# Perceiver block with a routed feed-forward layer: the 64 leftover rows of Wd in both partition halves

## The chip, the cores and the metric

One NeuronCore of a Trainium2 chip runs the whole kernel in one launch. The metric is the device time of one execution in microseconds (us). The engines are named as in the profile: PE (TensorE matmuls), PEld (TensorE weight loads), DVE (VectorE), ACT (ScalarE), POOL (GpSimd) and SP (SyncE, which only issues DMA transfers here).

## The reference, cut to what matters

Input x has 16 x 64 = 1024 tokens of 512 values. Three steps each add to x: cross attention to a context of 256 rows per batch element, self attention with 16 heads, and a feed-forward layer. The change touches only the feed-forward layer:

```
w, sel = _routing(x, gate_w)           # 4 of 32 experts for each token
cw_large = zeros((T, 32)).at[rows, sel].add(w)
cw_small = zeros((T, 16)).at[rows, sel // 2].add(w)
large = _moe(x, Wg, Wu, Wd, cw_large)      # inner width 192
small = _moe(x, cWg, cWu, cWd, cw_small)   # inner width 128, one for each pair of experts
return large + 0.05 * small
# _moe: silu(x @ Wg) * (x @ Wu) * weight of the token, then @ Wd
```

All of it is float32. For one expert Wg and Wu are 512 x 192 and Wd is 192 x 512; 192 rows are one full set of 128 partitions and 64 leftover rows.

## The kernel before, in words

**Stages.** Up to about 290 us the kernel runs both attentions, tile by tile of 128 tokens, and finds for each token its four experts. POOL scatters (token, weight) entries into a list for each expert in DRAM (line 570). Then come the 32 experts, one after the other, and last an overflow block for experts that got more than 208 tokens, whose number is found at run time. A plain copy of the accumulated rows to the output ends it.

**One expert.** POOL gathers up to 208 token rows by the list (line 595). PE transposes them (lines 883 and 884, `turn_rows`). Precision is kept by parts: each operand is split into a high part, rounded to the matmul's input format (fp32r), and a low part, which is the rest. ACT makes the high part by a copy, DVE the low part by a subtraction (line 1405). A product is three matmuls: high with high, low with high, high with low. `gate_up` (line 910) does this for Wg, Wu and the pair's small weights: 60 matmuls of 208 columns. ACT and DVE apply silu and the product and split the result into `aT`. `down` (line 934) multiplies `aT` by Wd and by the small cWd: a block of 128 tokens takes eight matmuls of 512 columns, and a second block is done only where the expert has more than 128 tokens. DVE and ACT scale the result by the tokens' weights (`y_out`), and POOL adds the rows to an accumulator in DRAM (line 607).

**The leftover 64 rows.** `aT[0][:, 1, :]` holds for these 64 rows the low part of the activations in partitions 0 to 63 and the high part in 64 to 127. Wd's leftover rows come by DMA into partitions 64 to 127 of `raw_d[:, 1, :]` only (line 443); partitions 0 to 63 there are cleared once (line 1369). ACT makes the high part of Wd in three copies (lines 1093 to 1095): the first 128 rows, the leftover rows in place, and the leftover rows again into partitions 0 to 63. So one matmul of 128 rows gives low times high plus high times high; the last product, high times low, uses partitions 64 to 127 alone, 64 rows. DVE's subtraction for Wd covers the whole tile already (`d_lo`, line 1432).

**What sets the order.** Each engine runs its own program, written out by hand, and waits on semaphores.

- PE, in step x: `turn_rows(x+1)`, `gate_up(x)`, `down(x-1)`.
- ACT, in step x: high parts of rows and of Wg/Wu for x+1, silu for x, `d_hi(x)`, `a_hi(x)`, `y_out(x-1)`. DVE follows in the same order with the low parts.
- SP, in step x: the list of x+3 (after the transposes of x-1), Wg/Wu of x+2 (after their low part of x), Wd of x+1 (after Wd's low part of x-1), then the second copy of the list of x. The raw tiles are double buffered, and SP takes one thing after the other.
- POOL, in step x: the gather for x+3, then the adds of x-1, which wait for `y_out(x-1)` and for the adds before them to have landed.
- Before the first expert SP loads Wg/Wu and the small weights of expert 0, waits for `pads_zero` (DVE's memsets, line 1376), and then loads Wd of expert 0, its small counterpart and Wg/Wu of expert 1, ahead of its wait for the finished lists (line 469).
- The overflow block reads `raw_d[0][:, 1, :]` as it is (line 968), against activations whose partitions 0 to 63 are zero there; its weights are awaited as seven transfers (line 957).

Of the kernel before, what the change touches and what calls it, by code (L numbers as in the profile page):

```python
# [23 lines left out]
P = 128  # L24
CREDIT = 2
DMA = 16
# [22 lines left out]
def perceiver_moe(nc, x, ctx_in, mask, w_q, w_k, w_v, w_o, gate_w, Wg, Wu, Wd, cWg, cWu, cWd, out):  # L49
# [11 lines left out]
    F2 = FI - P  # L61
# [24 lines left out]
    with ExitStack() as stack:  # L86
        def sb(name, shape, dt=F32):
            return stack.enter_context(nc.sbuf_tensor(name, shape, dt))
# [4 lines left out]
        def flat(t):  # L93
            return t[:, :, :].rearrange("p a b -> p (a b)")
# [122 lines left out]
        raw_d = [flat(wT["wv"])[:, n * 2 * D:(n + 1) * 2 * D].rearrange("p (k d) -> p k d", k=2) for n in range(2)]  # L217
# [4 lines left out]
        dn = [[sb(f"dn_{part}{n}", [P, 2, D], F32R) for part in ("hi", "lo")] for n in range(2)]  # L222
# [16 lines left out]
        d_loaded = [sem("d_loaded0"), sem("d_loaded1")]  # L239
# [6 lines left out]
        pads_zero = sem("pads_zero")  # L246
# [18 lines left out]
        sv = {n: sem(n) for n in sc_names}  # L265
# [105 lines left out]
        def _(sp):  # L371
# [68 lines left out]
            def load_d(x, dst, q):  # L440
                w = Wd[bass.ds(x, 1)].rearrange("o i d -> (o i) d")
                sp.dma_start(dst[:, 0, :], w[FI - P:FI, :]).then_inc(q, DMA)
                sp.dma_start(dst[P - F2:P, 1, :], w[0:F2, :]).then_inc(q, DMA)

            def load_c(x, q):
                for s, w in ((0, cWg), (1, cWu)):
# [15 lines left out]
            sp.wait_ge(sig["o_done"], T + CREDIT)  # L462
            load_gu(0, raw_gu[0], gu_loaded[0])
            load_c(0, c_loaded)
            sp.wait_ge(pads_zero, 1)
            load_d(0, raw_d[0], d_loaded[0])
            load_cd(0, cd_loaded)
            load_gu(1, raw_gu[1], gu_loaded[1])
# [200 lines left out]
        def _(pe):  # L669
# [254 lines left out]
            def down_block(x, blk):  # L924
                a, w, cw = aT[x.par], dn[x.par], cdn[x.pair_par]
                pe.wait_ge(sg[f"y{blk}_done"], x.e + CREDIT)
                tokens, half = slice(blk * P, (blk + 1) * P), slice(F2, P)


                terms = [(a[pa][:, 0, tokens], w[pw][:, 0, :]) for pa, pw in PARTS]  # L930
                terms += [(a[0][:, 1, tokens], w[0][:, 1, :]), (a[0][half, 1, tokens], w[1][half, 1, :])]
                terms += [(a[pa][:, 2, tokens], cw[pw][:, :]) for pa, pw in PARTS]
                for n, (lhsT, rhs) in enumerate(terms):
                    last = nc.tensor.matmul(y_bank[blk][:, :], lhsT, rhs, start=(n == 0), stop=(n == len(terms) - 1))  # L934
                return last
# [15 lines left out]
            def block_c(k):  # L951
                pe.wait_ge(sv["c_gathered"], (k + 1) * DMA)
                for c in range(NC):
                    last = nc.tensor.transpose(tp[0][:, c * P:(c + 1) * P], xg[0][:, 0, c::NC], ident[:, :])
                last.then_inc(sv["c_xT_full"], 1)
                pe.wait_ge(sv["c_xT_done"], k + 1)
                pe.wait_ge(sv["c_w_loaded"], (k + 1) * (7 * DMA))
                for j in range(3):
                    for s in range(1 if j == 1 else 2):
                        for c in range(NC):  # L960
                            o = 2 * P if j else s * P
                            lhsT = raw_gu[0][:, c, o:o + P] if j < 2 else raw_c[:, s, c, :]
                            last = nc.tensor.matmul(g_bank[j][:, s * P:(s + 1) * P], lhsT, xn1T[:, c, :],
                                                    start=(c == 0), stop=(c == NC - 1))
                last.then_inc(sv["c_gu_done"], 1)
                pe.wait_ge(sv["c_mul_done"], k + 1)
                for j in range(3):
                    rhs = raw_d[0][:, j, :] if j < 2 else raw_cd
                    last = nc.tensor.matmul(y_bank[0][:, :], act_a[:, j, 0:P], rhs, start=(j == 0), stop=(j == 2))
                last.then_inc(sv["c_y_full"], 1)  # L970
# [4 lines left out]
        def _(act):  # L975
            for n in "xexp_done qT_done vsb_done sexp0_done sexp1_done lexp_done".split():
                act.sem_inc(sig[n], CREDIT)
            copy = nc.scalar.copy
# [108 lines left out]
                nc.scalar.activation(act_g[:, 2, :], g_bank[2][:, 0:CAP], ACT.Silu).then_inc(sg["silu_done"], 1)  # L1087

            def d_hi(x):
                act.wait_ge(d_loaded[x.par], (x.half + 1) * (2 * DMA))  # L1090
                act.wait_ge(sg["y0_full"], x.e - 1 + CREDIT)
                act.wait_ge(sg["y1_full"], x.e - 1 + CREDIT)
                copy(dn[x.par][0][:, 0, :], raw_d[x.par][:, 0, :])  # L1093
                copy(dn[x.par][0][F2:P, 1, :], raw_d[x.par][F2:P, 1, :])  # L1094
                last = copy(dn[x.par][0][0:F2, 1, :], raw_d[x.par][F2:P, 1, :])  # L1095
                if x.first_of_pair:
                    act.wait_ge(cd_loaded, (x.half + 1) * DMA)
                    last = copy(cdn[x.pair_par][0][:, :], raw_cd)  # L1098
                last.then_inc(sg["dhi_done"], 1)
# [38 lines left out]
        def _(dve):  # L1138
            v = nc.vector
# [4 lines left out]
            class Chain:  # L1144

                base, k = 0, 0
# [218 lines left out]
                dve.sem_inc(sg[n], c * CREDIT)  # L1365

            dve.wait_ge(sig["o_done"], T + CREDIT)
            for n in range(2):
                v.memset(raw_d[n][0:P - F2, 1, :], 0.0)
            v.memset(act_a[0:P - F2, 1, :], 0.0)  # L1370
            for n in range(2):
                for part in range(2):

                    last = v.tensor_copy(aT[n][part][:, :, CAP:2 * P], chunks(zrow[:, 0:3 * (2 * P - CAP)], 2 * P - CAP))
# [136 lines left out]
```

## Time and profile before

| | |
|---|---|
| runs of the kernel before | 696.96, 699.85 and 1514.28 us; median 699.85 |
| profiled execution | span 694.5 us from first to last instruction; the page gives no other total of it |
| PE busy | 602.8 us (87%) |
| PEld busy | 497.2 us (72%) |
| DVE busy | 424.4 us (61%) |
| ACT busy | 304.7 us (44%) |
| POOL busy | 257.4 us (37%) |
| DMA | 103.25 MB, mean 149 GB/s |
| chain that ended last | PE 46% of the span, DMA 4%; by line: 910 29%, 934 14%, 883 3% |

The busy shares are means over stages with different limits: PE stands idle in parts of the attention stage and around 290 us, and has no idle slice from 320 us to 640. A matmul's end is modelled and matmuls are pipelined, so the distance between the starts of two matmuls says more than the duration of one. "Idle before" is the time in which the engine had nothing running just ahead of an instruction, with what ended it.

### The profile page before, as it was taken

How to read it: one execution, taken by the hardware profiler on the slowest of the kernel's cores; microseconds unless marked ns; L12 is line 12 of the kernel's file. 1: busy time of each engine (PE TensorE's matmuls, PEld its weight loads, DVE VectorE, ACT ScalarE, POOL GpSimd, SP SyncE). 2: the span in 40 equal slices, each digit the busy share in tenths (PEclk: the TensorE clock that was granted, in tenths of full speed). 3: DMA queues.
4: the chain of work that ended last, by engine and by line, in shares of the span. 5: the costliest groups of instructions: out<-in, count | busy, mean ns of one | idle time of the engine just before them, and what ended most of it. 6: DMA issues, size and time to landing. Idle time of an engine off the chain costs nothing.

```text
span 694.5 us, 14534 instructions
## 1 busy us (share of the span) xinstructions
PE 602.8 (87%) x5118; PEld 497.2 (72%) x5119; DVE 424.4 (61%) x839; ACT 304.7 (44%) x528; POOL 257.4 (37%) x212
## 2 busy tenths in 40 slices
PE   4899898898989874059999999999999999999870
PEld 3678585765848562059898989889988998989750
DVE  2655856657585664827765665576757876668410
ACT  2332231312213120138665566566665776656410
POOL 5000112030302202332755544545566575473430
PEclk9999999999999997559999999999999999999996
DMA  8603031230301003375889878977998899985555
GB/s 312 229 2 110 1 109 32 77 90 18 108 0 46 15 17 104 90 208 172 211 224 243 199 183 215 212 193 171 263 242 211 222 226 232 249 215 130 127 92 144
DMA packets 92553, 103.25 MB, mean 149 GB/s; under 512 B 25776, under 2 KB 59568, under 8 KB 92496
## 3 DMA queue, kind: packets, MB, share of 16 engines
q1 hardware_dynamic: 78640, 74.03, 36.3%
q0 software_dynamic: 13888, 28.88, 20.5%
q8 instruction: 16, 0.26, 0.2%
q14 instruction: 9, 0.07, 0.0%
HBM read 83.43 MB, written 21.55 MB: 151 GB/s over the span
## 4 chain that ended last, share of the span: by engine, by line
PE 46%; DMA 4%; issue 2%; POOL 2%; ACT 1%; DVE 1%; SPq 0%; POOLq 0%; DVEq 0%; ACTq 0%
PE pair L910 17%; PE bank L934 14%; PE bank L910 12%; PE tpair L883 3%; DMA ctx_sb<-xn_scratch,idx 2%; DMA x_scratch<-ctx_sb,back 1%; PE tpair L884 1%; POOL x_scratch L607 1%; POOL ctx_sb L595 1%; DMA idx_c<-list_scratch 0%; ACT ctx_sb L1109 0%; ACT dn_hi L1095 0%; ACT dn_hi L1094 0%; ACT dn_hi L1093 0%; DVE aT_lo L1405 0%
## 5 line engine op out<-in xcount | busy, mean ns | idle before, releaser
L607 POOL DMA_INDIRECT x_scratch<-ctx_sb,back x64 | 129.4, 2021 | 141.0 <-issue 74.0
L595 POOL DMA_INDIRECT ctx_sb<-xn_scratch,idx x64 | 71.1, 1111 | 39.2 <-issue 24.7
L519 POOL TENSOR_TENSOR rstd<-vare,neghalf 128x1 f32<-128x1 f32 x24 | 13.6, 565 | 189.1 <-DVE vare L1158 188.8
L910 PE MATMUL bank<-xT_hi,gu_hi 128*128 128x208 f32 x256 | 72.9, 285 | 0.0
L910 PE MATMUL bank<-xT_lo,gu_hi 128*128 128x208 f32 x256 | 71.3, 279 | 0.0
L910 PE MATMUL bank<-xT_hi,gu_lo 128*128 128x208 f32 x256 | 70.8, 277 | 0.0
L910 PE MATMUL pair<-xT_lo,cgu_hi 128*128 128x208 f32 x256 | 70.6, 276 | 0.0
L910 PE MATMUL pair<-xT_hi,cgu_lo 128*128 128x208 f32 x256 | 70.1, 274 | 0.0
L910 PE MATMUL pair<-xT_hi,cgu_hi 128*128 128x208 f32 x256 | 69.9, 273 | 0.0
L1405 DVE TENSOR_TENSOR dn_lo<-wvT,dn_hi 128x1024 fp32r<-128x1024 f32 x32 | 39.2, 1225 | 50.0 <-ACT cdn_hi L1098 32.4
L883 PE MATMUL tpair<-ident,ctx_sb 128*128 128x128 f32 x128 | 33.2, 320 | 26.9 <-DMA ctx_sb<-xn_scratch,idx 26.9
L1065 ACT CAST xT_hi<-tpair 128x832 fp32r<-128x832 f32 x32 | 27.2, 849 | 54.2 <-PE tpair L884 54.2
L910 PEld LDWEIGHTS bank<-xT_hi,gu_hi 128*128 128x128 f32 x256 | 50.3, 197 | 0.0
L910 PEld LDWEIGHTS bank<-xT_hi,gu_lo 128*128 128x128 f32 x256 | 50.0, 195 | 0.0
L910 PEld LDWEIGHTS bank<-xT_lo,gu_hi 128*128 128x128 f32 x256 | 49.9, 195 | 0.0
L910 PEld LDWEIGHTS pair<-xT_hi,cgu_hi 128*128 128x128 f32 x256 | 49.2, 192 | 0.0
L910 PEld LDWEIGHTS pair<-xT_hi,cgu_lo 128*128 128x128 f32 x256 | 49.2, 192 | 0.0
L910 PEld LDWEIGHTS pair<-xT_lo,cgu_hi 128*128 128x128 f32 x256 | 49.2, 192 | 0.0
L883 PEld LDWEIGHTS tpair<-ident,ctx_sb 128*128 128x128 f32 x128 | 26.7, 208 | 29.3 <-issue 24.7
L570 POOL DMA_INDIRECT list_scratch<-entry,slot x32 | 32.3, 1009 | 40.4 <-DVE slot L1292 30.7
L1087 ACT ACTIVATE probs_buf<-pair 128x208 f32<-128x208 f32 x32 | 11.0, 345 | 80.0 <-PE pair L910 80.0
L1405 DVE TENSOR_TENSOR xT_lo<-tpair,xT_hi 128x832 fp32r<-128x832 f32 x32 | 32.6, 1020 | 21.1 <-ACT xT_hi L1065 20.5
(221 smaller groups left out, 1590.4 us busy)
## 6 DMA issues: line engine op xcount, KB each, us to landing
wvT<-in_L_ffn_Wd_dram SPq DMA_DIRECT2D x33, 256.0 KB, 4.8
ctx_sb<-in_ctx_dram SPq DMA_DIRECT2D x8, 1024.0 KB, 5.2
wqT<-in_L_ffn_Wg_dram SPq DMA_DIRECT2D x17, 384.0 KB, 5.1
wqT<-in_L_ffn_Wu_dram SPq DMA_DIRECT2D x17, 384.0 KB, 6.6
wkT<-in_L_ffn_Wg_dram SPq DMA_DIRECT2D x16, 384.0 KB, 4.2
wkT<-in_L_ffn_Wu_dram SPq DMA_DIRECT2D x16, 384.0 KB, 6.0
woT<-in_L_ffn_cWg_dram SPq DMA_DIRECT2D x17, 256.0 KB, 6.1
woT<-in_L_ffn_cWu_dram SPq DMA_DIRECT2D x17, 256.0 KB, 8.0
```

The source lines that it names most:

```text
L519: nc.gpsimd.tensor_tensor(rstd[:, col:col + 1], vare[:, col:col + 1], neghalf[:, :], ALU.pow).then_inc(sig[f"{n}_rstd"], 1)
L570: nc.gpsimd.indirect_dma_start(list_dram, bass.IndirectOffsetOnAxis(ap=slot[:, x.par, k:k + 1], axis=0), entry[:, x.par, k, :], None).then ...
L595: return nc.gpsimd.indirect_dma_start(dst, None, xn_dram, bass.IndirectOffsetOnAxis(ap=at, axis=0))
L607: return nc.gpsimd.indirect_dma_start(acc_dram, bass.IndirectOffsetOnAxis(ap=at, axis=0), src, None, compute_op=ALU.add)
L883: nc.tensor.transpose(tp[c // 2][:, o:o + P], xg[x.par][:, 0, c::NC], ident[:, :])
L884: last = nc.tensor.transpose(tp[c // 2][:, o + P:o + CAP], xg[x.par][0:CAP2, 1, c::NC], ident[0:CAP2, 0:CAP2])
L910: last = nc.tensor.matmul(dst, lhsT(pw, c), xs[px][:, c, :], start=(c == 0 and n == 0), stop=(c == NC - 1 and n == 2))
L934: last = nc.tensor.matmul(y_bank[blk][:, :], lhsT, rhs, start=(n == 0), stop=(n == len(terms) - 1))
L1065: copy(xT[x.par][0][:, :, :].rearrange("p (a c) n -> p a (c n)", a=2), tpair[:, :, 0:2 * CAP]).then_inc(sg["xhi_done"], 1)
L1087: nc.scalar.activation(act_g[:, 2, :], g_bank[2][:, 0:CAP], ACT.Silu).then_inc(sg["silu_done"], 1)
L1405: return v.tensor_tensor(dst_of(parts[1]), src, plain(dst_of(parts[0])), ALU.subtract)
```

## The change

Wd's leftover rows are loaded twice, once into each partition half, by two transfers in place of one. The memsets of that half and SP's wait for them go. ACT makes Wd's high part in one copy of 128 x 1024. The high-times-low matmul takes all 128 rows: low plus high activations times the low part of Wd, so that the product of the two low parts, which was left out, is now in the sum. Three counts of awaited transfers follow.

```diff
@@ -440,7 +440,8 @@
             def load_d(x, dst, q):
                 w = Wd[bass.ds(x, 1)].rearrange("o i d -> (o i) d")
                 sp.dma_start(dst[:, 0, :], w[FI - P:FI, :]).then_inc(q, DMA)
-                sp.dma_start(dst[P - F2:P, 1, :], w[0:F2, :]).then_inc(q, DMA)
+                for half in range(2):
+                    sp.dma_start(dst[half * F2:(half + 1) * F2, 1, :], w[0:F2, :]).then_inc(q, DMA)
 
             def load_c(x, q):
                 for s, w in ((0, cWg), (1, cWu)):
@@ -462,7 +463,6 @@
             sp.wait_ge(sig["o_done"], T + CREDIT)
             load_gu(0, raw_gu[0], gu_loaded[0])
             load_c(0, c_loaded)
-            sp.wait_ge(pads_zero, 1)
             load_d(0, raw_d[0], d_loaded[0])
             load_cd(0, cd_loaded)
             load_gu(1, raw_gu[1], gu_loaded[1])
@@ -924,11 +924,11 @@
             def down_block(x, blk):
                 a, w, cw = aT[x.par], dn[x.par], cdn[x.pair_par]
                 pe.wait_ge(sg[f"y{blk}_done"], x.e + CREDIT)
-                tokens, half = slice(blk * P, (blk + 1) * P), slice(F2, P)
+                tokens = slice(blk * P, (blk + 1) * P)
 
 
                 terms = [(a[pa][:, 0, tokens], w[pw][:, 0, :]) for pa, pw in PARTS]
-                terms += [(a[0][:, 1, tokens], w[0][:, 1, :]), (a[0][half, 1, tokens], w[1][half, 1, :])]
+                terms += [(a[0][:, 1, tokens], w[part][:, 1, :]) for part in range(2)]
                 terms += [(a[pa][:, 2, tokens], cw[pw][:, :]) for pa, pw in PARTS]
                 for n, (lhsT, rhs) in enumerate(terms):
                     last = nc.tensor.matmul(y_bank[blk][:, :], lhsT, rhs, start=(n == 0), stop=(n == len(terms) - 1))
@@ -954,7 +954,7 @@
                     last = nc.tensor.transpose(tp[0][:, c * P:(c + 1) * P], xg[0][:, 0, c::NC], ident[:, :])
                 last.then_inc(sv["c_xT_full"], 1)
                 pe.wait_ge(sv["c_xT_done"], k + 1)
-                pe.wait_ge(sv["c_w_loaded"], (k + 1) * (7 * DMA))
+                pe.wait_ge(sv["c_w_loaded"], (k + 1) * (8 * DMA))
                 for j in range(3):
                     for s in range(1 if j == 1 else 2):
                         for c in range(NC):
@@ -1087,12 +1087,10 @@
                 nc.scalar.activation(act_g[:, 2, :], g_bank[2][:, 0:CAP], ACT.Silu).then_inc(sg["silu_done"], 1)
 
             def d_hi(x):
-                act.wait_ge(d_loaded[x.par], (x.half + 1) * (2 * DMA))
+                act.wait_ge(d_loaded[x.par], (x.half + 1) * (3 * DMA))
                 act.wait_ge(sg["y0_full"], x.e - 1 + CREDIT)
                 act.wait_ge(sg["y1_full"], x.e - 1 + CREDIT)
-                copy(dn[x.par][0][:, 0, :], raw_d[x.par][:, 0, :])
-                copy(dn[x.par][0][F2:P, 1, :], raw_d[x.par][F2:P, 1, :])
-                last = copy(dn[x.par][0][0:F2, 1, :], raw_d[x.par][F2:P, 1, :])
+                last = copy(dn[x.par][0][:, :, :], raw_d[x.par])
                 if x.first_of_pair:
                     act.wait_ge(cd_loaded, (x.half + 1) * DMA)
                     last = copy(cdn[x.pair_par][0][:, :], raw_cd)
@@ -1365,8 +1363,6 @@
                 dve.sem_inc(sg[n], c * CREDIT)
 
             dve.wait_ge(sig["o_done"], T + CREDIT)
-            for n in range(2):
-                v.memset(raw_d[n][0:P - F2, 1, :], 0.0)
             v.memset(act_a[0:P - F2, 1, :], 0.0)
             for n in range(2):
                 for part in range(2):
```


## Rows read from the trace of the kernel before

**Rows 1.** Busy time by stretch of the loop: stretch, length, each engine, PEclk, DMA share, GB/s.
```profile
322.00:482.00 160.00, 160.00 (x1136) 140.19 (x1135) 106.38 (x142) 102.51 (x168) 83.80 (x53) 1.00 0.84 209
482.00:516.00 34.00, 34.00 (x250) 30.08 (x248) 23.84 (x34) 21.89 (x37) 22.32 (x14) 1.00 0.91 230
516.00:588.00 72.00, 70.96 (x538) 64.41 (x538) 52.24 (x69) 50.99 (x84) 41.63 (x27) 1.00 0.92 229
588.00:646.00 58.00, 58.00 (x412) 50.69 (x411) 37.70 (x52) 37.38 (x63) 31.62 (x19) 1.00 0.78 186
```

**Rows 2.** Timeline, PE matmuls inside a down block: start us, us, engine line op.
```profile
412.41 0.39 PE L934 MATMUL bank<-dn_hi,aT_lo 128*128 128x512 f32 x1
412.64 0.39 PE L934 MATMUL bank<-dn_lo,aT_hi 128*128 128x512 f32 x1
412.88 0.40 PE L934 MATMUL bank<-dn_hi,aT_hi 128*128 128x512 f32 x1
413.20 0.49 PE L934 MATMUL bank<-dn_lo,aT_hi 64*128 64x512 f32 x1
413.62 0.50 PE L934 MATMUL bank<-cdn_hi,aT_hi 128*128 128x512 f32 x1
413.96 0.39 PE L934 MATMUL bank<-cdn_hi,aT_lo 128*128 128x512 f32 x1
```

**Rows 3.** Timeline, weight loads of the same block; idle time before, in brackets.
```profile
412.65 0.19 PEld L934 LDWEIGHTS bank<-dn_hi,aT_hi 128*128 128x128 f32 x1
413.20 0.18 PEld L934 LDWEIGHTS bank<-dn_lo,aT_hi 64*128 64x128 f32 x1 [0.37 <-issue]
413.62 0.19 PEld L934 LDWEIGHTS bank<-cdn_hi,aT_hi 128*128 128x128 f32 x1 [0.24 <-issue]
```

**Rows 4.** Line 934 alone by stretch: PE busy (instructions), PEld busy, PEclk, DMA, GB/s.
```profile
320.00:644.00 324.00, 104.25 (x352) 60.33 (x352) 1.00 0.86 212
644.00:696.00 52.00, 13.36 (x40) 7.72 (x40) 0.82 0.54 122
```

**Rows 5.** Timeline of ACT, the three copies of the last expert.
```profile
655.91 0.61 ACT L1093 CAST dn_hi<-wvT 128x512 fp32r<-128x512 f32 x1
656.53 0.61 ACT L1094 CAST dn_hi<-wvT 64x512 fp32r<-64x512 f32 x1
657.16 0.62 ACT L1095 CAST dn_hi<-wvT 64x512 fp32r<-64x512 f32 x1
```

**Rows 6.** Groups by line: count | busy, mean ns of one | idle before.
```profile
L1073 ACT CAST cgu_hi<-woT 128x1024 fp32r<-128x1024 f32 x15 | 15.8, 1050 | 0.0
```

**Rows 7.** Chain that ended last, tail: start us, us, what.
```profile
647.83 0.60 ACT ctx_sb L1109
...
652.14 1.74 DMA idx_c<-list_scratch
```

**Rows 8.** Timeline of SP's issues, start of the expert phase.
```profile
282.06 0.51 SPq L443 DMA_DIRECT2D wvT<-in_L_ffn_Wd_dram  x1
...
283.83 0.63 SPq L438 DMA_DIRECT2D wkT<-in_L_ffn_Wu_dram  x1
...
289.61 1.92 SPq L453 DMA_DIRECT2D idx<-list_scratch  x4
```

**Rows 9.** Busy time by stretch, columns as in rows 1.
```profile
284.00:288.00 4.00, 0.00 (x0) 0.00 (x0) 3.86 (x5) 0.00 (x0) 1.10 (x1) 0.50 0.92 227
...
548.00:558.00 10.00, 10.00 (x78) 9.12 (x77) 6.99 (x11) 6.60 (x13) 5.93 (x5) 1.00 1.04 269
```

**Rows 10.** Timeline of POOL, the last scatter of list entries.
```profile
283.62 1.48 POOL L570 DMA_INDIRECT list_scratch<-entry,slot  x1 [0.30 <-issue]
```

**Rows 11.** Timeline of DVE, the two memsets.
```profile
279.57 1.03 DVE L1369 MEMSET wvT<- 64x512 f32 x2 [0.76 <-DVE slot L1292]
```

**Rows 12.** DMA queue of SP, 310 to 670 us: packets, MB, share of 16 engines.
```profile
q1 hardware_dynamic: 61168, 47.98, 47.2%
```

**Rows 13.** Timeline of PE, first transpose of rows gathered late.
```profile
580.20 0.38 PE L883 MATMUL tpair<-ident,ctx_sb 128*128 128x128 f32 x1 [1.04 <-DMA ctx_sb<-xn_scratch,idx]
```

## Prediction, written before the result was known

> **What bounds the kernel now.** I read the table of busy time by stretch first. From 322 to 646 us, the loop over the 32 experts, TensorE is busy all the time but for about 1 us, at full granted clock, while VectorE and ScalarE are busy two thirds of it [rows 1]. So whatever shortens TensorE's own sequence there shortens the span, as long as its inputs still come in time. Next I read the timeline of TensorE inside one down block (eight matmuls of 512 columns, line 934). The reader should look at the distances between starts. They are 0.23 us from the second to the third matmul and 0.24 to the fourth; then 0.32 to the 64-row one, 0.42 from it to the next, and 0.34 after that [rows 2]. The timeline of weight loads says why: the load for the fourth matmul starts as the third begins, so it is hidden, but the 64-row load starts only with its own matmul, after 0.37 us of idle time, and the 128-row load after it again waits 0.24 us [rows 3]. Loads of the full height run beside the matmul ahead of them; the load of half height, and the one that follows it, do not.
>
> **The 64-row matmul, made 128 rows.** The instruction count stays at eight a block; the fifth gets the shape of its neighbours, so its step and the two beside it should become a neighbour's. The three steps are 413.96 - 412.88 = 1.08 us; three ordinary ones are 3 x 0.23 = 0.69 [rows 2]. That frees 0.39 us a block. Bounds: 0.36 with 0.24 a step; nothing at all if the excess has another cause (the third rival). More than 0.39 would need steps shorter than the neighbours', which no row shows. Matmuls at line 934 number 352 from 320 to 644 us and 40 after it, so 44 and 5 blocks [rows 4]. The 44 are those of experts 0 to 28: 15 of these 29 have two blocks, 14 have one. In the loop they lie on TensorE's sequence without a gap: 44 x 0.39 = **17.2 us**.
>
> A rule speaks against this. The rows have full-height loads overlapping a running full-height matmul [rows 2, 3]. The Trainium skill, "TensorE: Matmul & The Clock Gate", Part 3 (The mechanism), says that a weight load overlaps matmuls in flight only when its row group differs; by it a 128-row load could never hide behind a 128-row matmul, and widening would win nothing: the sum would be that of the third rival. The trace disagrees.
>
> **One copy for three on ScalarE.** Lines 1093 to 1095 take 0.61 + 0.61 + 0.62 us [rows 5]; a copy of 128x1024, the new shape, takes 1.05 at line 1073 [rows 6]. So ScalarE is 0.8 us earlier with Wd's high part in every expert. In the loop TensorE's full sequence covers that: worth nothing directly, though the low part on VectorE, and `y_out` behind it on both engines, come up to 0.8 earlier against TensorE. At the end it counts. The chain that ended last leaves TensorE after expert 30's gate-and-up matmuls and goes on through this copy, the cast of the activations and `y_out` of expert 29, then the first list of the overflow block, which GpSimd waits for before it adds expert 29's rows [rows 7]. From there adds, landings and the store follow one another. So the tail starts 0.8 earlier, and the five blocks behind 644 us are not counted, being beside it. The overflow block's own extra half load comes while the first of these adds lands and could cost as much as half an expert's load time below (0.2); bounds 0.4 to 1.0, taken **0.8**, the difference of the copies.
>
> **The start.** SP no longer waits for the cleared padding. Wd of expert 0, its small counterpart and Wg/Wu of expert 1, issued up to 284.5 us, move some 7 us forward, right behind the loads before them. In doing so they pass SP's wait, while GpSimd's last four scatters of list entries keep their place. Today this burst (2 + 1 + 2 transfers, one more after) fills the DMA engines from 284 to 288 us at a share of 0.92 [rows 8, 9], just when the last scatter, issued by 285.1 [rows 10], has to land before SP may fetch the lists at 289.6 [rows 8]. That landing takes 4.5 us. With the burst mostly over, it should be nearer to 1.7 us, the landing of the small list in the tail [rows 7]. All gathers, and TensorE's first work, follow from it. Gain between -0.5 (the extra half load delays the scatters instead) and 2.8 (4.5 - 1.7); I take **1.5**, about the middle, since the moved burst still overlaps the first of the four scatters. The two memsets of 64x512 that VectorE drops take 1.03 us [rows 11], covered by that same wait for the lists; they count for nothing, and for 1.03 if VectorE were the later one.
>
> **The extra load.** Each expert gains one transfer of 128 KB, and SP one issue of 0.5 us [rows 8]. SP waits for VectorE at each of its weight loads, and the raw tile is fetched a whole expert ahead, so issue and wait are covered. The DMA engines are less idle. The hardware queue moved 47.98 MB in 47.2% of 360 us, 3.54 us of all sixteen engines per MB [rows 12]; 0.131 MB is 0.46 us an expert. By stretch the engines are now used 0.84 x 160 + 0.91 x 34 + 0.92 x 72 + 0.78 x 58 = 277 us out of 324, 0.85 [rows 1]. After the change 277 + 29 x 0.46 = 290 in 324 - 17 = 307: 0.95. In the tightest stretch, 516 to 588 us with seven experts and seven blocks, it is (66.2 + 3.2) / (72 - 2.7) = 1.00, against 1.04 seen over 10 us [rows 9]. What is late next is therefore the gather of token rows. Already one came late: its transposes started at 580.2, after 1.04 us of idle time on TensorE [rows 13]. The gather stands behind the previous adds on GpSimd, which wait for `y_out` (0.8 earlier now) and for the landing of the adds before them. Bounds: 0, if ScalarE's 0.8 pays for the queueing; 5.5, if all 14 one-block experts of the loop give back their 0.39. I take a loss of **2.0**: some 0.3 to 0.5 for each of the five experts in the tight stretch.
>
> **Sum.** 17.2 + 0.8 + 1.5 - 2.0 = 17.5 us off the profiled span of 694.5, which is 677.0. The two runs near that span, 696.96 and 699.85 (the median), are 2.5 and 5.4 above it; the profiled execution's own total is not given. Against the median: 682.3 us.
>
> **Rivals.**
> (1) *The gathers and adds set the pace in one-block experts.* Their engine time grows by 0.46 us while TensorE needs 0.39 less, so those 14 experts keep their period; only the 15 two-block experts, with 0.8 us less to do out of a longer period, gain. 30 x 0.39 + 0.8 + 1.5 = 14.0: 685.9, or up to 691 if the late gathers cost 5 us on top. For: the stretch at 1.00 and the late gather. Against: over a span of 324 us only that one wait of 1 us, and the adds' release 0.8 earlier. Chance 0.27.
> (2) *The DMA engines become the bound everywhere* (slower). If bursts and GpSimd's order allow no more than the mean share of now, 0.854, the loop needs 290.2 / 0.854 = 339.8, 15.8 more than 324; less 2.3 at the ends that is +13.5, or 713.4. It turns from gain to loss where the share that can be held is under 290.2 / (324 + 2.3) = 0.89. Against: 0.91 and 0.92 have been held for 34 and 72 us [rows 1], 1.04 for ten [rows 9]. Chance 0.06.
> (3) *The long steps stay*: they come from something else than the half height, such as the change of stationary tile. Then 0.8 + 1.5 - 2.0: 699.6. Against: from the third to the fourth matmul the tile and the operand change too, and it takes 0.24 [rows 2]. Chance 0.05.
>
> **How the numbers follow.** The sum itself has 0.62. Two per cent, about what a measurement of this kernel can tell from no change, is 14.0 us, a time of 685.9. The first case lies beyond it but for some 0.06; the first rival sits on it, with 0.1 beyond; the third is within; half of the second is past +2% (713.8). Faster 0.66, same 0.31, slower 0.03. The sum's own range is 677.5 (no loss, start 2.8, and part of the 2.9 us between the two runs) to 686; with the first rival it reaches 691, leaving out the other two and the far ends.
>
> **What would show it.** The steps of a down block all 0.23 to 0.25, a block 1.87 us instead of 2.26, no idle time ahead of the fifth and sixth weight load. One copy of about 1.05 at `d_hi`. Lists fetched at 286 to 288 instead of 289.6. DMA share 0.93 to 1.0 in the loop; TensorE's waits for gathers some 2 to 4 us in all instead of 1. Wrong would be: steps over 0.3 us left in the block, waits for gathers beyond 6 us, or ScalarE waiting for weights, which it does not do now in the loop.

## The result, and the profile after

The changed kernel takes 673.46 us (median of four runs, 672.18 to 674.43) against 698.41 for the kernel before beside it: a ratio of 0.9652, interval 0.963 to 0.9673. It is faster by 25 us, and faster than the range that was predicted. (One of the four runs of the kernel before, 1514.28 us, is a disturbed one; the ratio leaves it out.) The profiled run took 673.06 us, of which 671.0 lie between the first and the last instruction.

From the page of the changed kernel:

```profile
PE 586.6 (87%) x5118; PEld 503.9 (75%) x5119; DVE 424.8 (63%) x837; ACT 277.8 (41%) x464; POOL 254.2 (38%) x212
...
DMA packets 95193, 107.57 MB, mean 160 GB/s; under 512 B 26304, under 2 KB 60096, under 8 KB 95136
```

PE's busy time falls by 16 us (from 602.8) and ScalarE's by 27; 4.32 MB more are moved.

**The steps.** Timeline of TensorE's matmuls in one down block of the changed kernel, which answers to [rows 2] (start us, us, engine line op):

```profile
381.04 0.39 PE L934 MATMUL bank<-dn_hi,aT_lo 128*128 128x512 f32 x1
381.27 0.39 PE L934 MATMUL bank<-dn_lo,aT_hi 128*128 128x512 f32 x1
381.50 0.40 PE L934 MATMUL bank<-dn_hi,aT_hi 128*128 128x512 f32 x1
381.74 0.39 PE L934 MATMUL bank<-dn_lo,aT_hi 128*128 128x512 f32 x1
381.96 0.40 PE L934 MATMUL bank<-cdn_hi,aT_hi 128*128 128x512 f32 x1
382.20 0.39 PE L934 MATMUL bank<-cdn_hi,aT_lo 128*128 128x512 f32 x1
```

and the weight loads of the same block, which answer to [rows 3]:

```profile
381.27 0.19 PEld L934 LDWEIGHTS bank<-dn_hi,aT_hi 128*128 128x128 f32 x1
381.50 0.19 PEld L934 LDWEIGHTS bank<-dn_lo,aT_hi 128*128 128x128 f32 x1
381.74 0.19 PEld L934 LDWEIGHTS bank<-cdn_hi,aT_hi 128*128 128x128 f32 x1
```

All steps are 0.22 to 0.24 us; the idle times in brackets are gone; each load starts with the matmul ahead of its own. A one-block expert's down phase is now 1.87 us (2.27 before), a two-block one 3.69 (4.53).

**The loop.** Busy time by stretch of the changed kernel, columns and stages as in [rows 1]:

```profile
318.00:478.00 160.00, 160.00 (x1215) 151.78 (x1214) 114.92 (x153) 96.53 (x149) 89.18 (x57) 1.00 0.94 235
478.00:498.00 20.00, 19.73 (x150) 18.37 (x149) 14.41 (x18) 13.02 (x20) 12.30 (x8) 1.00 1.04 259
498.00:562.00 64.00, 64.00 (x503) 61.21 (x503) 46.81 (x65) 41.14 (x65) 39.38 (x26) 1.00 1.02 252
562.00:622.00 60.00, 60.00 (x469) 57.34 (x468) 44.43 (x59) 36.39 (x56) 36.46 (x23) 1.00 0.92 223
```

TensorE is still full. The DMA share, the last column but one, is up in every stretch, and 1.02 to 1.04 over 84 us, where before it was 0.91 to 0.92. Yet the gathers are not late. Waits of the changed kernel from 312 to 625 us (total us, times, longest us), against the 1.04 of [rows 13]:

```profile
PE tpair L883 <- DMA ctx_sb<-xn_scratch,idx: 0.3, 1, 0.3
```

**The start.** SP's issues in the changed kernel, answering to [rows 8]:

```profile
275.98 1.15 SPq L444 DMA_DIRECT2D wvT<-in_L_ffn_Wd_dram  x2
...
278.41 0.63 SPq L438 DMA_DIRECT2D wkT<-in_L_ffn_Wu_dram  x1
...
287.80 1.92 SPq L454 DMA_DIRECT2D idx<-list_scratch  x4
```

GpSimd's last scatter, answering to [rows 10], the first issue of expert 0's gather and the last one of expert 1's:

```profile
285.63 0.96 POOL L570 DMA_INDIRECT list_scratch<-entry,slot  x1 [0.30 <-issue]
290.57 0.99 POOL L595 DMA_INDIRECT ctx_sb<-xn_scratch,idx  x1 [3.99 <-DMA idx<-list_scratch]
...
294.81 0.91 POOL L595 DMA_INDIRECT ctx_sb<-xn_scratch,idx  x1 [0.30 <-issue]
```

The same four microseconds as in the first of [rows 9], where the DMA share was 0.92; it is now the last column but one of

```profile
284.00:288.00 4.00, 0.00 (x0) 0.00 (x0) 3.86 (x5) 0.00 (x0) 2.28 (x2) 0.50 0.16 42
```

and in shorter stretches the end of the moved burst, and the time of the last scatter:

```profile
283.00:284.00 1.00, 0.00 (x0) 0.00 (x0) 0.96 (x2) 0.00 (x0) 0.69 (x2) 0.50 1.10 329
...
286.00:288.00 2.00, 0.00 (x0) 0.00 (x0) 1.93 (x3) 0.00 (x0) 0.58 (x1) 0.50 0.02 1
```

The first transposes of the first two experts:

```profile
295.03 0.46 PE L883 MATMUL tpair<-ident,ctx_sb 128*128 128x128 f32 x1 [17.15 <-DMA ctx_sb<-xn_scratch,idx]
...
300.04 0.49 PE L883 MATMUL tpair<-ident,ctx_sb 128*128 128x128 f32 x1 [3.38 <-DMA ctx_sb<-xn_scratch,idx]
```

In the kernel before, the last issue of expert 1's gather and the first transpose of its rows were

```profile
297.02 0.91 POOL L595 DMA_INDIRECT ctx_sb<-xn_scratch,idx  x1 [0.30 <-issue]
```

```profile
304.04 0.49 PE L883 MATMUL tpair<-ident,ctx_sb 128*128 128x128 f32 x1 [3.04 <-DMA ctx_sb<-xn_scratch,idx]
```

The lists are fetched 1.2 us after the last scatter's issue ended (287.80 - 286.59), where it took 4.5 (289.61 - 285.10). The one copy on ScalarE, the last expert's, stands for the three of [rows 5]:

```profile
632.75 1.04 ACT L1093 CAST dn_hi<-wvT 128x1024 fp32r<-128x1024 f32 x1
```

**Where the time went.** The profiled runs, cut at the start of VectorE's last slot cast (the end of the work ahead of the lists), TensorE's first gate-and-up matmul, the first down block and the down block of expert 29. "Stalls" is by how much the loop's transposes, gate-and-up groups and down blocks, each from its start to the start of the next, take longer in sum than the ordinary one of their kind, to within 0.1. It is more than the idle time that the profile shows (1.04 before, 0.27 changed, 5.65 with two extra loads), since a matmul's modelled end lies behind the next start.

| kernel, us | slot cast | to gate-up | to first down | loop (stalls) | tail | span |
|---|---|---|---|---|---|---|
| before | 278.65 | 26.78 | 16.19 | 322.65 (1.5) | 50.18 | 694.5 |
| changed | 279.95 | 21.48 | 16.85 | 303.67 (0.5) | 49.04 | 671.0 |
| wide matmul only | 278.18 | 27.13 | 15.98 | 304.82 (1.7) | 51.78 | 677.9 |
| early loads only | 279.82 | 19.98 | 15.88 | 321.20 (0.1) | 51.39 | 688.3 |
| changed, three copies | 281.53 | 20.86 | 15.45 | 305.55 (2.5) | 52.05 | 675.5 |
| changed, late loads | 281.65 | 25.89 | 16.32 | 303.72 (0.6) | 49.87 | 677.5 |
| before, two half matmuls | 279.69 | 27.58 | 15.51 | 332.03 (0.4) | 54.26 | 709.1 |
| changed, one extra load | 280.79 | 20.74 | 15.78 | 304.31 (1.2) | 50.45 | 672.1 |
| changed, two extra loads | 280.98 | 23.81 | 15.76 | 310.41 (7.3) | 50.25 | 681.3 |
| changed, gathers first | 278.57 | 20.14 | 16.07 | 303.73 (0.6) | 50.37 | 668.9 |
| that, long work ahead | 278.42 | 26.94 | 14.46 | 303.64 (0.5) | 50.62 | 674.1 |
| that, short work ahead | 281.68 | 19.17 | 14.46 | 304.87 (1.8) | 51.98 | 672.2 |
| changed, once more | 281.06 | 20.94 | 15.71 | 303.60 (0.4) | 49.37 | 670.7 |

From before to changed: +1.30 ahead of the lists, -5.30 at the start, +0.66, -18.98 in the loop, -1.14 in the tail, together -23.46. The first of these is no effect of the change: the work up to the slot cast is the same in all thirteen profiles, and it ends anywhere from 278.2 to 281.7. So a single profile's span is worth no more than about 3 us; differences between two rows are read stage by stage.

### The profile page after: what moved, and what is told of

Read it like the earlier page. It is cut to its first block, busy times and chain, and to the rows that moved or that the text cites. A ratio compares the mean times of both kernels' runs of the same rounds, so it can differ in the third digit from the quotient of the medians.

```text
span 671.0 us, 14544 instructions
## 1 busy us (share of the span) xinstructions
PE 586.6 (87%) x5118; PEld 503.9 (75%) x5119; DVE 424.8 (63%) x837; ACT 277.8 (41%) x464; POOL 254.2 (38%) x212
## 4 chain that ended last, share of the span: by engine, by line
PE 55%; issue 22%; DMA 7%; POOL 6%; DVE 6%; ACT 1%; SPq 1%; POOLq 0%; DVEq 0%; ACTq 0%
PE pair L910 17%; PE bank L910 12%; PE bank L934 11%; POOL list_scratch L570 3%; PE tpair L682 3%; PE tpair L883 3%; PE bank L709 2%; DMA ctx_sb<-xn_scratch,idx 2%; DMA x_scratch<-ctx_sb,back 2%; PE bank L740 2%; PE tpair L884 1%; POOL x_scratch L607 1%; POOL rstd L519 1%; PE bank L732 1%; DMA x_in<-in_x_dram 1%
## 5 line engine op out<-in xcount | busy, mean ns | idle before, releaser
L607 POOL DMA_INDIRECT x_scratch<-ctx_sb,back x64 | 125.0, 1953 | 124.3 <-issue 52.5
L910 PEld LDWEIGHTS bank<-xT_hi,gu_hi 128*128 128x128 f32 x256 | 50.6, 198 | 0.0
L910 PEld LDWEIGHTS bank<-xT_lo,gu_hi 128*128 128x128 f32 x256 | 50.2, 196 | 0.0
L883 PEld LDWEIGHTS tpair<-ident,ctx_sb 128*128 128x128 f32 x128 | 26.7, 208 | 22.9 <-issue 18.1
```

Of the source, the lines that this page charges most:

```text
L607: return nc.gpsimd.indirect_dma_start(acc_dram, bass.IndirectOffsetOnAxis(ap=at, axis=0), src, None, compute_op=ALU.add)
L883: nc.tensor.transpose(tp[c // 2][:, o:o + P], xg[x.par][:, 0, c::NC], ident[:, :])
L910: last = nc.tensor.matmul(dst, lhsT(pw, c), xs[px][:, c, :], start=(c == 0 and n == 0), stop=(c == NC - 1 and n == 2))
```

## The experiments

**1. The wide matmul alone.** The kernel before, with only the matmul widened. No extra load, late burst, three copies. The lower 64 rows of the low part are not the reference's there, so the sum is another one; the work is the same.

```diff
-terms += [(a[0][:, 1, tokens], w[0][:, 1, :]), (a[0][half, 1, tokens], w[1][half, 1, :])]
+terms += [(a[0][:, 1, tokens], w[part][:, 1, :]) for part in range(2)]
```

> The kernel before, with the high-times-low matmul taking all 128 rows and nothing else (partitions 0 to 63 of Wd's low part hold minus the high part there, so this product is not the reference's). Theory, the steps of the down blocks are most of the gain and need neither the extra load nor the single copy: a block takes 1.87 us, the loop from the first to the thirtieth down block shrinks by 17 to 18 us, the start stays as before (first gate-and-up matmul near 305), total about 680 to 682 us, 17 to 18 under before. With the late gathers as before (1.5 us in all) or up to 2 us worse, because the single copy is missing. Rival A, the extra load costs 2 us or more that the single copy hid: then this kernel, which has no extra load, loses less to late gathers than the changed one (under 0.6 us). Rival B, half height is not the cause: steps of 0.32 to 0.42 stay, total 698.

Measured: 681.51 us, ratio 0.9759 (0.9718 to 0.9799), 17.4 under the kernel before on that chip. The loop falls by 17.8 with stalls as they were (1.5 and 1.7); the start does not move. The steps are worth what the prediction said, and alone they are 70% of the gain.

**2. The early loads alone, and the change without them.** First the kernel before without SP's wait for the padding; the memsets stay:

```diff
 load_c(0, c_loaded)
-sp.wait_ge(pads_zero, 1)
 load_d(0, raw_d[0], d_loaded[0])
```

> The kernel before, with only SP's wait ahead of expert 0's Wd removed (the memsets stay, the matmul stays 64 rows). Theory, the start's gain is the order of transfers: the list entries land about 1.2 us after the last scatter instead of 4.5, the two first gathers get ahead of the second burst of weights, the first gate-and-up matmul comes 3 to 5 us earlier, total 694 to 695 against 698.4, 3 to 5 us under before. Rival, the start came from VectorE's missing memsets or is chance from run to run: no gain beyond 1 us, lists fetched near 289.6.

Then the changed kernel with that wait put back; the memsets are gone:

```diff
 load_c(0, c_loaded)
+sp.wait_ge(pads_zero, 1)
 load_d(0, raw_d[0], d_loaded[0])
```

> The changed kernel with SP's wait for the padding kept ahead of expert 0's Wd. Theory, the start's gain is the order of transfers: the lists are fetched again some 4 us or more after the last scatter, first gate-and-up matmul 3 to 5 us later, total 676.5 to 678.5. Rival, the missing memsets made the gain: total within 1 us of the changed kernel's 673.5.

Measured: 690.5 for the early loads alone, ratio 0.9888 (0.9846 to 0.9929), and 679.02 for the change without them, 0.9717 (0.9677 to 0.9756). The early loads alone gain 8.4 in medians, more than expected: 6.8 at the start and 1.4 in stalls, of which the second is within what this stage varies. Taking them out of the changed kernel gives 5.6 back, a little more than expected, 4.4 of it at the start. Both directions say that the start is worth 4 to 7 us, not 1.5. GpSimd's last scatter, SP and the DMA engines with the early loads alone:

```profile
284.79 1.49 POOL L569 DMA_INDIRECT list_scratch<-entry,slot  x1 [0.30 <-issue]
```

```profile
287.48 1.92 SPq L453 DMA_DIRECT2D idx<-list_scratch  x4
...
295.74 0.55 SPq L438 DMA_DIRECT2D wqT<-in_L_ffn_Wg_dram  x1
```

```profile
284.00:288.00 4.00, 0.00 (x0) 0.00 (x0) 3.86 (x5) 0.00 (x0) 1.97 (x2) 0.50 0.02 3
```

and with the burst late again in the changed kernel:

```profile
287.33 0.96 POOL L571 DMA_INDIRECT list_scratch<-entry,slot  x1 [0.30 <-issue]
```

```profile
286.42 0.63 SPq L438 DMA_DIRECT2D wkT<-in_L_ffn_Wu_dram  x1
...
292.26 1.92 SPq L454 DMA_DIRECT2D idx<-list_scratch  x4
```

```profile
288.00:292.00 4.00, 0.00 (x0) 0.00 (x0) 3.86 (x5) 0.00 (x0) 0.29 (x1) 0.50 0.61 197
```

The last scatter's issue ends at 286.28 in the first, 288.29 in the second: 1.2 us to the fetch with the DMA engines free (share 0.02), 4.0 with the burst on them. The memsets decide nothing: they are there in the first, which is fast, and absent in the second, which is slow.

**3. One copy, and more loads.** The changed kernel with ScalarE's three copies put back:

```diff
-last = copy(dn[x.par][0][:, :, :], raw_d[x.par])
+copy(dn[x.par][0][:, 0, :], raw_d[x.par][:, 0, :])
+copy(dn[x.par][0][F2:P, 1, :], raw_d[x.par][F2:P, 1, :])
+last = copy(dn[x.par][0][0:F2, 1, :], raw_d[x.par][0:F2, 1, :])
```

> The changed kernel with Wd's high part made in three copies again (128x512 and two of 64x512), all else as changed. Theory, the 0.8 us of ScalarE pay for the extra load: waits for gathers grow from 0.6 us to 2 to 4 us in the loop, and the tail is 0.8 longer, total 675.5 to 678, 2 to 4 over the changed kernel. Rival, the DMA engines had room anyway and the copies are covered: only the tail's 0.8, total about 674.3.

Measured: 678.26, ratio 0.9723 (0.9676 to 0.977), 4.8 over the changed kernel; of the profiled spans' 4.5, 1.6 lie ahead of the lists and are chance, 1.9 are stalls and 3.0 the tail, less 2.0 in the rest. In the times the copy's worth is clear: all four runs with three copies (677.51 to 681.74) lie above all ten of the changed kernel (671.96 to 675.82). By this pair of profiles it is about 2 us in the loop and up to 3 behind it; each share rests on one profile. Its waits from 312 to 625 us:

```profile
PE tpair L883 <- DMA ctx_sb<-xn_scratch,idx: 1.9, 2, 1.0
```

Then the changed kernel with one, and with two, more loads of 128 KB an expert into tiles that nobody reads. The second's two loads fill the two partition halves of such a tile; the tiles' declaration and the overflow block's count of transfers are left out here:

```diff
 for half in range(2):
     sp.dma_start(dst[half * F2:(half + 1) * F2, 1, :], w[0:F2, :]).then_inc(q, DMA)
+for k in range(1):                                          # 2 in the second
+    sp.dma_start(spare[0 if dst is raw_d[0] else 1][:, k, :], w[0:F2, :]).then_inc(q, DMA)
...
-act.wait_ge(d_loaded[x.par], (x.half + 1) * (3 * DMA))
+act.wait_ge(d_loaded[x.par], (x.half + 1) * (4 * DMA))  # 5 in the second
```

> The changed kernel with one more transfer of 128 KB an expert into a spare tile that nothing reads. Two such cost 7.3 us of waits at one-block experts and 9 us in all. Theory, the edge lies between: waits of 2 to 4 us in the loop, total 676 to 679. Rival, the cost is in proportion from the first load on, so that the changed kernel's own extra load cost as much: waits of 3.6 us more and total 678 to 680.

> The changed kernel with two more transfers of 128 KB an expert into a spare tile that nothing reads (awaited with Wd). Engine time grows by 2 x 0.46 us an expert over the 1.00 to 1.03 that the tight stretch shows. Theory, the DMA engines are at the edge where two or more one-block experts follow each other, and only there: waits for gathers or weights of 5 to 12 us in all, nearly all at one-block experts, total 680 to 690. Rival A, they have more room than their share says (packets overlap): total within 3 us of the changed kernel's 673.5. Rival B, they are the bound in every expert already: 29 x 0.9 = 26 us more, about 700.

Measured: 672.76 with one, ratio 0.9629 (0.9588 to 0.967), which is the changed kernel's own time; and 682.63 with two, 0.9768 (0.9705 to 0.9831), 9 us more. Stalls in the loop: 0.5 with none, 1.2 with one, 7.3 with two. One load more costs nothing that shows, so neither the theory of that run (676 to 679) nor its rival of a proportional cost (678 to 680) came true; the next load does cost, though its four runs lie far apart (677.7 to 686.12). Tight stretch with one and with two:

```profile
495.00:562.00 67.00, 66.04 (x519) 63.00 (x518) 49.77 (x67) 42.74 (x68) 39.50 (x26) 1.00 1.07 271
```

```profile
497.00:575.00 78.00, 73.94 (x582) 69.87 (x582) 55.44 (x73) 48.71 (x76) 39.86 (x29) 1.00 1.10 267
```

and the waits of the one with two loads:

```profile
PE tpair L886 <- DMA ctx_sb<-xn_scratch,idx: 5.7, 6, 2.0
```

With the second load the bytes moved no longer rise (271, then 267 GB/s) and TensorE waits, for gathers, in five of six cases in one-block experts. That is the first rival of the prediction, met only two loads further on.

**4. The long steps again, twice.** The kernel before with its half-height matmul issued twice in a row. The product is then added twice.

```diff
-terms += [(a[0][:, 1, tokens], w[0][:, 1, :]), (a[0][half, 1, tokens], w[1][half, 1, :])]
+terms += [(a[0][:, 1, tokens], w[0][:, 1, :])] + 2 * [(a[0][half, 1, tokens], w[1][half, 1, :])]
```

> The kernel before with its 64-row matmul issued twice in a row (nine matmuls a block; that product counts double, so the output is not the reference's). Theory, the cost sits in the two changes between 128 and 64 rows: the second half-height matmul, at the same height and the same rows as the one ahead of it, adds an ordinary step of 0.23 us; a block takes 2.50 us and the excess stays 0.39; loop 322.7 + 44 x 0.23 = 333, total about 709. Rival, each half-height matmul pays for itself, because its weight load never hides: it adds 0.42 us or more; a block takes 2.69 us or more, loop 341, total about 717 or more.

Measured: 711.87 us, ratio 1.0197 (1.0152 to 1.0242); the one-block down phase is 2.51 us, 0.24 more than before: one ordinary step. Matmuls and weight loads of one block ("x2" is the pair of half height):

```profile
356.43 0.40 PE L934 MATMUL bank<-dn_hi,aT_hi 128*128 128x512 f32 x1
356.76 0.73 PE L934 MATMUL bank<-dn_lo,aT_hi 64*128 64x512 f32 x2
357.42 0.50 PE L934 MATMUL bank<-cdn_hi,aT_hi 128*128 128x512 f32 x1
357.76 0.40 PE L934 MATMUL bank<-cdn_hi,aT_lo 128*128 128x512 f32 x1
```

```profile
356.75 0.29 PEld L934 LDWEIGHTS bank<-dn_lo,aT_hi 64*128 64x128 f32 x2 [0.36 <-issue]
357.41 0.19 PEld L934 LDWEIGHTS bank<-cdn_hi,aT_hi 128*128 128x128 f32 x1 [0.37 <-issue]
357.52 0.19 PEld L934 LDWEIGHTS bank<-cdn_hi,aT_lo 128*128 128x128 f32 x1
```

From 356.43 to 357.76 there are four steps in 1.33 us; four ordinary ones are 0.93. The excess is 0.40, the same as with one such matmul (0.39). So it belongs to the change from 128 rows to 64, out and back, and not to each half-height matmul. The Trainium skill, "TensorEngine Tiling (Array Packing)", Key Properties, says that a change of the tiling mode, and not just of the tile, drains TensorE. The trace agrees in that the cost comes once with the change, and gives the price; the draining itself is not seen in it. Nor does every change of height cost this: in the transposes 128 and 80 rows alternate, and their weight loads show no idle time:

```profile
358.24 0.20 PEld L884 LDWEIGHTS tpair<-ident,ctx_sb 80*128 80x128 f32 x1
358.34 0.21 PEld L883 LDWEIGHTS tpair<-ident,ctx_sb 128*128 128x128 f32 x1
```

**5. The start again: the gathers ahead of the next loads.** In the changed kernel SP issues Wg and Wu of expert 2 at 294.83, before the gather of expert 1 has been issued (to 295.72). Here SP waits for that gather first:

```diff
+if isinstance(x.e, int) and x.e == 0:
+    sp.wait_ge(gathered[1], 2 * DMA)
 sp.wait_ge(sg["wlo_done"], x.e + 1 + CREDIT)
 load_gu(nxt2.e, raw_gu[x.par], gu_loaded[x.par])
```

> The changed kernel with one more wait: SP holds the second burst of weights (expert 2's Wg and Wu and what follows) back until expert 1's gathered rows have landed. Theory, the second gather is slow because that burst runs beside it: it lands about 2.5 us after its last issue instead of 4.3, and the first gate-and-up matmul comes 1.5 to 2 us earlier, total 671.5 to 672.5. Rival, the landing is the gather's own time: no gain, or a loss where the later burst makes expert 2's weights late: 673 to 675.

```profile
297.34 0.46 PE L885 MATMUL tpair<-ident,ctx_sb 128*128 128x128 f32 x1 [2.09 <-DVE xT_lo L1403]
```

The gather's last issue ended at 294.34, so its rows were in use 3.0 us later, against 4.3 in the changed kernel and 6.1 in the one before; TensorE waits for VectorE there, no longer for a DMA. The start falls from 21.48 to 20.14, but the time, 673.33 (ratio 0.9655, 0.9619 to 0.9691), is the changed kernel's. A gain of 1 to 2 us was expected; runs of one kernel differ by more than that, so the start's 1.3 us is seen in the profile and not in the time.

**6. Work for TensorE ahead of its start.** TensorE is idle for 17 us ahead of the first transposes, and the first gate-and-up group after it takes 9.15 us in the changed kernel (8.03 in its second profile below), where later ones take 6.77. So the kernel of experiment 5, with matmuls of no use (their results are not read) in that gap: 20 ahead of the first transposes and 4 between the first and the second; then 12 and 2.

```diff
 pe.wait_ge(counted, 1)
+def warm(n):
+    for _ in range(n):
+        nc.tensor.matmul(y_bank[0][:, :], ident[:, :], xn3[:, 0, :], start=True, stop=True)
+warm(20)        # 12 in the second
 turn_rows(Expert(0, 0))
+warm(4)         # 2 in the second
```

> The kernel with the second burst held back, and TensorE given 20 matmuls of 512 columns, whose result nothing reads, while it waits for the first gather, and 4 more ahead of the second one's transposes. Theory, the first gate-and-up group takes 9.15 us in place of 6.77 because TensorE's granted clock there is 0.5 after the idle time ahead of it: with work ahead of it the group takes 6.8 to 7.5, and the total is 1.5 to 2.5 under the kernel with the burst held back alone. Rival, the clock falls again in the gap between, or the added matmuls delay the transposes: no gain, or up to 2 us lost.

> As the kernel with the burst held back and added matmuls, but 12 and 2 of them instead of 20 and 4. Each took 0.9 us (two passes of 0.45), so the 20 ran until 300.1 and held the first transposes up by 6.5 us. Twelve end near 292, before the first gather lands, two fit ahead of the second's transposes. Theory: first gate-and-up group about 6.8 to 7.5 us instead of 9, its start near 298.5 to 299, total 1.5 to 2.5 under the changed kernel, 671 to 672. Rival: the few us without work ahead of the first transposes bring the clock back to half, or the gain is lost in the chance of the start: total as the changed kernel.

Beside the second, on the same chip, the changed kernel once more:

> The changed kernel as it is, beside the others on one chip. Its first result was 673.46 us, ratio 0.9652; expected again 672 to 675, loop 303.5 to 304, waits for gathers under 1 us. If the time from the last token slot to the first gate-and-up matmul is not 21 to 22 us again but 25 or more, the start's gain was chance.

TensorE's timeline with 20 and 4:

```profile
280.90 19.36 PE L943 MATMUL bank<-xn,ident 128*128 128x512 f32 x40 [4.55 <-DVE cnt_i L1385]
300.09 0.27 PE L885 MATMUL tpair<-ident,ctx_sb 128*128 128x128 f32 x1
```

and with 12 and 2:

```profile
284.16 12.26 PE L943 MATMUL bank<-xn,ident 128*128 128x512 f32 x24 [4.54 <-DVE cnt_i L1385]
296.61 0.39 PE L885 MATMUL tpair<-ident,ctx_sb 128*128 128x128 f32 x1 [0.19 <-DMA ctx_sb<-xn_scratch,idx]
...
300.85 0.34 PE L912 MATMUL bank<-xT_hi,gu_hi 128*128 128x208 f32 x1
```

Granted clock (the last column but two) behind the idle time in the changed kernel, and with 12 and 2 ahead:

```profile
295.00:301.00 6.00, 2.59 (x13) 2.30 (x14) 1.02 (x1) 0.85 (x1) 2.58 (x3) 0.50 0.89 259
```

```profile
296.00:300.00 4.00, 3.47 (x14) 1.79 (x14) 1.57 (x2) 0.85 (x1) 2.25 (x4) 1.00 0.38 109
```

Each of these matmuls appears as two, 0.45 to 0.5 us apiece, so 20 of them take 19.4 us and hold the transposes up: the start is 26.9 us in place of 20.1. Still, the first gate-and-up group takes 6.77 us in both, an ordinary one, and from its first matmul to the first down block it is 14.46 us, against 15.5 to 16.9 in every kernel without that work. With 20 and 4 the time is 677.19, ratio 0.9704 (0.9672 to 0.9737), 3.9 over experiment 5 on the same chip. With 12 and 2 it is 670.2, 0.9597 (0.9566 to 0.9629); the changed kernel beside it has 673.22, 0.9647 (0.9613 to 0.9681). Six of the seven runs with 12 and 2 (669.3 to 670.74) lie under all six of the changed kernel (671.96 to 675.82); the seventh, 674.23, is the profiled one. It beats the kernel before clearly, and the changed one by some 3 us, with intervals that still touch.

## Why the prediction was right or wrong

The sum gave 677.0 for the span; it is 671.0. Its steps against what was measured:

| step | predicted | measured | off |
|---|---|---|---|
| the 64-row matmul | -17.2 | -18.1 | -0.9 |
| the extra load (stalls in the loop) | +2.0 | -1.0 | -3.0 |
| the start | -1.5 | -5.3 | -3.8 |
| the tail | -0.8 | -1.1 | -0.3 |
| ahead of the lists; gate-up to first down | 0 | +2.0 | +2.0 |
| span | -17.5 | -23.5 | -6.0 |

**The 64-row matmul: right.** 44 blocks, 0.39 us each in one-block experts and 0.42 in two-block ones: 14 x 0.393 + 15 x 0.840 = 18.1. Experiment 1 shows it alone, and experiment 4 that the cost comes with the change to 64 rows and back. The third rival (the long steps stay) is refuted, and so is the rule that the prediction weighed, from the Trainium skill, "TensorE: Matmul & The Clock Gate", Part 3 (The mechanism): the full-height load at 381.50 runs beside the full-height matmul of 381.50.

**The start: the mechanism right, the size wrong.** The term was bounded by one landing, the scatters', at 2.8, and taken at about half of that because the moved burst "still overlaps the first of the four scatters". Three things failed. The scatters' landing fell not to 1.7 but to 1.2, so 3.3 were there to be had, and nearly all came (3.1 at the fetch). The halving was wrong: the moved burst does overlap the first scatters (DMA share 1.10 from 283 to 284 us), but SP waits for the last one, issued to 286.59, and by then the engines are free (0.02 from 286 to 288). And the prediction followed the burst only as far as the fetch of the lists: "all gathers, and TensorE's first work, follow from it". They do more than follow. The rows of expert 1's gather used to be in use 6.1 us after its last issue (304.04 - 297.93), and now 4.3 (300.04 - 295.72), which is another 1.8; 0.4 lies in the issues between. In sum 3.1 + 0.4 + 1.8 = 5.3. The order of SP's next loads against that gather sets its landing: 6.1 to 6.9 where those loads go out 3.4 us ahead of the end of the gather's issue (before, experiments 1 and 4, and the late loads of experiment 2), 5.5 with 2.1 (two extra loads), 3.6 to 4.3 with 0.9 (the changed kernel twice, with three copies, with one extra load), and 2.4 to 3.1 where they go out after it (experiment 5, the short work ahead, and the early loads alone; there TensorE waits for VectorE, so the rows may have landed sooner). The Trainium skill, "DMA: Bandwidth & Descriptors", Queues, rings and completion order, says that a transfer's count of completion lands on a DMA engine only behind every earlier write of that engine, of other queues too. The trace agrees: GpSimd's last scatter lands late behind loads on SP's queue (4.0 to 5.0 us with the burst on the engines, 1.2 to 1.6 without). That the scatter merely shares the engines with the burst would look the same here; no run tells the two apart.

**The extra load: priced at 2.0, and nothing of it shows.** The DMA share came out as worked out: 0.95 forecast for the loop, (0.94 x 160 + 1.04 x 20 + 1.02 x 64 + 0.92 x 60) / 304 = 0.96 measured. What failed is the step from there to "some 0.3 to 0.5 for each of the five experts in the tight stretch". It read a share of 1.00, near the 1.04 that had been seen, as the edge. Experiment 3 shows where the edge lies: 1.07 is still held with stalls of 1.2 us in the loop, and at 1.10 TensorE stalls for 7.3 us. The cost is not in proportion to the load: 0.7 us for the first load more, 6.1 for the second. The prediction's lower bound, "0, if ScalarE's 0.8 pays for the queueing", is what came nearest: with three copies the changed kernel stalls for 2.5, with one copy for 0.4 to 0.6 in five profiles and 1.8 in one; without the extra load, with three copies, it is 1.5, 1.7, 0.1 and 0.4 (before, experiment 1, the early loads alone, experiment 4). These overlap, so the -1.0 of the table is one pair of profiles and no gain that is shown; the load and the copy together cost nothing that can be told. Through what chain the copy pays is only partly shown: against experiment 3 `y_out` ends 0.7 us earlier (2.5 us after the start of a down block's last matmul, in place of 3.2, in the mean over 30 experts), but GpSimd's adds do not become shorter (4.3 us for the two of an expert, against 4.0) or start more promptly behind it (2.2 us in both).

**The tail: right within what can be told.** The four kernels with three copies (that with two half matmuls left out) have 50.2 to 52.1 us, the eight profiles with one copy 49.0 to 50.6 and once 52.0. The difference of the means is about 1, the spread in each group 2 to 3.

**The rivals.** The first (gathers and adds set the pace) is refuted for this change and shown for two loads more. The second (a mean share of 0.85 to 0.89 is all that can be held) is refuted by 0.96 over 304 us.

**From the span to the time.** The sum was set against the median of the runs shown, 5.3 us over the profiled span. Each profiled run since has lain only 2.0 to 2.1 over its own span, and the changed kernel's median 2.5. That is 2.8 of the 8.8 us by which the time was missed; the 6.0 of the steps are the rest.

**What stays open.** Why the work ahead of the lists ends 3.5 us apart in runs of the same instructions; by which of GpSimd's steps the one copy shortens the waits for gathers, and how much of that is chance; and whether the version with short work ahead is faster than the changed kernel by 3 us or by less. A product in two half-height matmuls on different rows, which would tell a change of row group from a change of height, was not tried.

## What to carry to other kernels

Look at the distances between starts of matmuls on a full TensorE, not at their durations: one matmul of half height in a row of full ones costs nearly two more of them, and filling its other half with rows that have to be loaded for it was far cheaper. When a burst of loads is moved, follow every small transfer that used to land behind it, not only the first, down to the work that uses it. A resource that is nearly full can cost next to nothing (0.5 and 1.2 us of stalls here) and with one load more a lot (7.3), so price added load by the slack of its consumer, and measure it with one and with two loads more.

## What was not expected of the hardware

- A change from 128 rows to 64 and back costs 0.39 to 0.42 us on TensorE at full granted clock, with one matmul of 64 rows in between or with two.
- A DMA share over 1 is seen over long stretches (1.02 for 64 us, 1.07 for 67, 1.10 for 78, the last with stalls), so 1 is not the limit of that figure. The bytes moved there are 252, 271 and 267 GB/s.
- GpSimd's last scatter of list entries lets the lists be fetched 1.2 us after its issue ended with the DMA engines free, and 4.0 to 5.0 us with SP's burst on them.
- A matmul of 128x512 with plain f32 operands takes two passes of 0.45 us at full granted clock (eight passes in 3.64 us, between the transposes of the version with 20 and 4); those in the down blocks, whose operands are cast to fp32r, take a step of 0.23.
- After the 17 us of idle time TensorE's granted clock is 0.50 (1.2 GHz) from 295 to 301 us and 0.73 in the mean over the next ten; with work ahead it is 1.00 (2.4 GHz) from 296 us on, and the stage behind it is 1.0 to 2.4 us shorter.
